# Eight tiles of x: tiles 4 to 7 in one load of 512 KB instead of two of 256 KB

## The edit

The last two loads of x, 256 KB each, become one of 512 KB. Its source is viewed as (partition, chunk, 2 tiles x 256), so each piece that lies together in memory stays 2 KB. Tiles 4 to 7 then share one semaphore. Every order of work stays as it was.

```diff
-X_LOADS = [(0, 1), (1, 1), (2, 2), (4, 2), (6, 2)]
+X_LOADS = [(0, 1), (1, 1), (2, 2), (4, 4)]
...
             for k, (i0, n) in enumerate(X_LOADS):
-                rows = x[i0 // CT * P:(i0 // CT + 1) * P, i0 % CT * EMBED:(i0 % CT + n) * EMBED]
-                sp.dma_start(xs[:, i0:i0 + n, :].rearrange("p t e -> p (t e)"), rows).then_inc(x_loaded[k], 16)
+                if n > CT:
+                    rows = x[i0 // CT * P:(i0 + n) // CT * P, :].rearrange("(c p) e -> p c e", p=P)
+                    to = xs[:, i0:i0 + n, :].rearrange("p (c t) e -> p c (t e)", t=CT)
+                else:
+                    rows = x[i0 // CT * P:(i0 // CT + 1) * P, i0 % CT * EMBED:(i0 % CT + n) * EMBED]
+                    to = xs[:, i0:i0 + n, :].rearrange("p t e -> p (t e)")
+                sp.dma_start(to, rows).then_inc(x_loaded[k], 16)
```

## The computation

```python
def reference(x, Wq, Wkv_down, Wk_up, Wv_up, weight):
    xn = _layernorm(x, axis=-1)
    return x + _L0_attn_ref(xn, Wq, Wkv_down, Wk_up, Wv_up) + _L0_ffn_ref(xn, weight)

# attention: q = xn @ Wq; c_kv = xn @ Wkv_down; k = c_kv @ Wk_up; v = c_kv @ Wv_up
#   rope on 12 of the 16 dimensions of q and k, scores * 1/4, causal mask, softmax, @ v
# ffn: x_deq = _quant_dequant(xn); w_deq = _quant_dequant(weight); x_deq @ w_deq.T
#   quant_dequant: blocks of 128 elements, s = max|block| / 448, fp8 e4m3, times s
```

## Baseline

| what | before |
|---|---|
| time, median of 3 (range) | 55.2 us (55.12 to 55.28) |
| profiled execution, its own time | 55.37 us |
| its span, slowest core (all cores) | 53.5 us (52.7 to 53.5) |
| busy share PE / DVE / ACT / POOL | 90% / 80% / 76% / 72% |
| chain that ended last | PE 43%, DVE 27%, DMA 12%, ACT 7% |
| loads of x: issue to landing | 256 KB: median 6.5 us; 128 KB: 2.7 us |
| granted TensorE clock | 0.986 to 1.0 of full speed |

### Its profile

One profiled execution on the slowest core, in us unless ns is written; L12 is line 12 of the kernel. 1 busy time (PEld: TensorE's weight loads), 2 busy tenths in 40 slices (PEclk: granted clock), 3 DMA queues, 4 the chain that ended last, 5 costly groups with the idle time before them and its releaser, 6 DMA issues.

```text
span 53.5 us, 1740 instructions; the slowest of 8 cores (52.7 to 53.5 us)
## 1 busy us (share of the span) xinstructions
PE 48.4 (90%) x641; PEld 32.8 (61%) x641; DVE 42.9 (80%) x141; ACT 40.6 (76%) x86; POOL 38.4 (72%) x91
## 2 busy tenths in 40 slices
PE   4999959999997999999999999999999999999700
PEld 2334748999975687847466446465457487779200
DVE  3449709999989999998999999999999892366330
ACT  1987784488479699499699558999998999997100
POOL 4789500023898999795999929999799997298900
PEclk9999999999999999999999999999999999999996
DMA  0699494000000000000000000000000000000053
GB/s 0 130 285 101 133 281 135 1 0 0 0 6 0 0 12 0 0 12 0 12 0 0 0 0 0 0 12 0 0 0 0 0 12 0 0 0 12 0 127 69
DMA packets 2264, 1.79 MB, mean 34 GB/s; under 512 B 1232, under 2 KB 1872, under 8 KB 2256
## 3 DMA queue, kind: packets, MB, share of 16 engines
q1 hardware_dynamic: 1152, 1.26, 11.2%
q10 hardware_dynamic: 1104, 0.43, 3.0%
HBM read 1.43 MB, written 0.26 MB: 32 GB/s over the span
## 4 chain that ended last, share of the span: by engine, by line
PE 43%; DVE 27%; DMA 12%; ACT 7%; issue 2%; SPq 1%; POOL 1%; DVEq 0%; ACTq 0%
DVE block_max L938 21%; DMA xs<-x 12%; PE ps L1194 10%; PE ps L1079 10%; PE ps L1172 4%; PE ps L1123 4%; PE ps L1071 3%; DVE amax L481 2%; ACT probs L799 2%; PE ps L1095 2%; ACT qk L534 2%; PE ps L1226 2%; SPq L565 1%; PE ps L1205 1%; POOL split L493 1%
## 5 line engine op out<-in xcount | busy, mean ns | idle before, releaser
L938 DVE TENSOR_REDUCE block_max<-ps 128x2 f32<-128x512 f32 (+1 forms) x40 | 22.7, 631 | 0.0
L799 ACT ACTIVATE probs<-ps,exp_scale 128x1024 f32<-128x1024 f32 (+1 forms) x20 | 19.8, 1030 | 1.3 <-PE ps L1172 1.0
L1123 PE MATMUL ps<-qk 48*128 48x256 f16 (+1 forms) x80 | 10.8, 260 | 0.0
L1194 PE MATMUL ps<-probs,v_sb 128*17 128x128 f32 (+1 forms) x216 | 10.0, 310 | 0.0
L1172 PE MATMUL ps<-qk 50*128 50x128 f16 (+1 forms) x108 | 7.5, 235 | 0.1
L1123 PEld LDWEIGHTS ps<-qk 48*128 48x128 f16 x80 | 5.1, 94 | 2.9 <-ACT probs L799 0.7
L1194 PEld LDWEIGHTS ps<-probs,v_sb 128*17 128x17 f32 x216 | 5.0, 97 | 2.1 <-issue 0.6
L651 POOL TENSOR_TENSOR summed<-scaled,raised 128x256 f32<-128x256 f32 (+1 forms) x9 | 6.1, 698 | 0.2
L661 POOL TENSOR_TENSOR quantized<-summed,raised 128x256 bf16<-128x256 f32 (+1 forms) x9 | 6.1, 701 | 0.1
L610 POOL TENSOR_TENSOR tabs<-table_sb,both_scales 128x112 f32<-128x112 f32 x4 | 1.4, 372 | 6.5 <-DVE both_scales L878 6.5
L1079 PE MATMUL ps<-wfold,xt_sb 128*128 128x192 f32 x32 | 5.5, 326 | 0.0
(11 more groups left out here) (138 smaller groups left out, 106.2 us busy)
## 6 DMA issues: line engine op xcount, KB each, us to landing
xs<-x SPq DMA_DIRECT2D x3, 256.0 KB, 6.5
xs<-x SPq DMA_DIRECT2D x2, 128.0 KB, 2.7
weights<-wqkv ACTq DMA_DIRECT2D x1, 192.0 KB, 2.9
out<-out_sb ACTq DMA_DIRECT2D x3, 64.0 KB, 1.7
table_sb<-table SPq DMA_DIRECT2D x1, 112.0 KB, 6.5
w_sb<-wffn SPq DMA_DIRECT2D x1, 64.0 KB, 6.2
out<-out_sb SPq DMA_DIRECT2D x1, 32.0 KB, 1.6
out<-out_sb ACTq DMA_DIRECT2D x1, 32.0 KB, 1.6
```

What stands on the lines that cost most here:

```text
L799: nc.scalar.activation(probs[:, k % PR, :, 0:w].rearrange("p (g b) n -> p b g n", b=PAIR_HEADS), ps[:, low:high + 1:high - low, 0:PAIR_HEA ...
L938: nc.vector.tensor_reduce(maxima, scores, axis=AX.X, op=ALU.max)\
L1123: ins = nc.tensor.matmul(words(half, PAIR_HEADS * w)[:, g * w:(g + 1) * w], qk[rows, i // CT, 1, g, q0:q0 + P], qk[rows, u, 0, g, 0:w], st ...
L1194: ins = nc.tensor.matmul(ps[32 * h:32 * h + VC, O_BANK, at:at + n * P], v_sb[:, j + m, h, :], probs[:, k % PR, h, m * n * P:(m + 1) * n * ...
```

## Forecast, written ahead of the run

The prediction took the kernel to wait for x there, first for tiles 2-3 until about 8.0 us, then for the joint load. It added 0.4 us of delay to 55.2 us for 55.6 us, range 55.0 to 56.1 us.

## On the chip

Slower: a run takes 0.74% more time than it did.

The kernel with the joint load takes 55.89 us (median of 7 runs, 55.79 to 55.96) against 55.28 us (median of 7, 55.12 to 55.7) for the kernel before: ratio 1.0074, 95% interval 1.0043 to 1.0104. It is slower by 0.7%. Ratios, mean times and mean spans leave out the executions in which a die fell into a second, slower state, and a ratio is not the quotient of the two medians (1.011 here).

The account below looks back on a forecast made before the run.

Parts of the forecast that it names:

- What bounds the kernel there: Start of the kernel: waits stand on the load of tiles 2-3 until about 8.0 us, then TensorE transposes chunks 1 and 2.
- When the joint load lands: Load of tiles 4-7: lands when the last load did or a little sooner, at 8.9 to 9.3 us.
- What TensorE loses: TensorE ahead of the transposes of chunk 2: stands 0.2 to 0.6 us waiting for the joint load.
- What VectorE loses: VectorE ahead of the statistics of tile 4: stands for a time similar to TensorE's 0.2 to 0.6 us.
- That it reaches the end: Both delays lie ahead of busy stretches of TensorE and VectorE and should reach the kernel's end nearly in full.
- the sum of 0.4 us: Whole kernel: the predicted net delay, added to 55.2 us to give 55.6 us.
- The other side: Tiles 2-3 land earlier, joint load by 8.2 us; all starts about 0.4 us sooner, end 54.8 us; chance of faster 0.17.

## Afterwards

### Why the prediction was right, and where it was off

The main cause: tiles 4-5 became usable only when tiles 6-7 had landed, and TensorE waits for tiles 4-5 ahead of its first projection. With the two loads of 256 KB kept and only that wait made common, the kernel took 1.0076 of the kernel before, and with the load of 512 KB on the same chip 1.0073. Their mean spans rose by 0.47 us with the joint load and by 0.43 us with the wait alone. So the loss is the coarser readiness; the larger transfer by itself accounts for 0.04 us of it, good to about 0.1 us. With the first projection moved ahead of the transposes of chunk 2, and the statistics of tiles 4 and 5 put back a little, the kernel with the 512 KB load stood at 1.0001 (0.9966 to 1.0036) by time, and 0.25 us above the kernel before by mean span.

- *What bounds the kernel there.* The forecast put the load of tiles 2-3 on the path, with TensorE starting at 8.0 us. In the kernel before that holds for the slowest core, which the forecast had read, and for two others by their chains of waits; on the five others the transposes of chunk 1 started behind TensorE's earlier work. The mean landing of tiles 2-3 was 6.5 us, and the mean start of those transposes 7.63 us.
- *When the joint load lands.* The forecast was "when the last one did or a little sooner, at 8.9 to 9.3 us": on the slowest core it landed at 9.07 us; in the mean of the cores at 8.6 us, as the last load had before. The first half is right, the stated time holds for the slow cores only.
- *What TensorE loses.* The forecast was 0.2 to 0.6 us ahead of the transposes of chunk 2. The idle time is there on six of eight cores, 0.20 to 1.25 us long; it is 0.48 us in the mean of all eight and 0.78 us on the slowest, above the stated range. The first projection matmul starts 0.56 us later in the mean. That the mean falls inside the range is partly luck, as two misses offset each other: the forecast took TensorE to be ready for chunk 2 at 8.67 us and the load to land near 9.1 us, and in the mean TensorE was ready near 8.3 us and the load landed at 8.6 us. The delay is shorter than the 0.9 us (7.7 to 8.6) by which tiles 4-5 came later, since they had lain ready before TensorE got to them.
- *What VectorE loses.* A similar delay was forecast to matter as well. It is there (0.72 us on the slowest core), but runs beside TensorE's: with two loads, the shared wait on TensorE alone gave a mean span of 53.49 us and on both engines 53.48 us, against 53.05 us without. Where the projection goes first, with the joint load, the chain of waits passes through the statistics on five of eight cores.
- *That it reaches the end.* From the first projection matmul to the end each core takes 44.3 to 44.7 us in both kernels, so the delay passes in full: mean span +0.59 us. How large the loss is depends on the measure: the ratio gives 0.0074 x 55.28 = 0.41 us, as the sum of 0.4 us had it, and the medians differ by 0.61 us. When the two kernels were timed once more on one chip, the one with the joint load stood 0.40 us higher in mean time and 0.47 us higher in mean span.
- *The other side.* The rival way held that tiles 2-3 land earlier and the joint load by 8.2 us, so that all starts sooner and the kernel gains 0.4 us. The first half came true (6.1 in place of 6.5 us) and was worth nothing, because TensorE took up chunk 1 only at 7.1 to 8.3 us; the second half did not hold, with 8.6 us in the mean.

The Trainium skill (Perfetto Trace Analysis, section DMA Optimizations) has it that splitting transfers may let work start sooner, and names as the case for it that the DMA engines are generally idle. Read backwards, this case's traces agree with the first part: with the two loads joined, the first projection matmul moved from 8.65 to 9.21 us in the mean. The DMA engines were not idle here, though: their mean busy share was 0.83 from 7 to 8 us on the slowest core before, and 0.76 after.

The Trainium skill (DMA: Bandwidth & Descriptors, section Bandwidth) advises to batch transfers to 1 MiB or more for at least 75% of peak, measured on loads that GpSimd issued. Here, at 512 KB on SyncE's queue, joining two overlapping loads brought x in no sooner, 8.6 us in the mean before and after. That page of the Trainium skill (section Why a DMA increments its semaphore by 16 and not by 1) has it that only the full count says that all data has landed. The trace of the slowest core agrees in that both engines, which wait for the full count, stand until the joint load lands at 9.07 us.

### What to carry to other kernels

One transfer is one moment of readiness: before joining loads, look up in the order of work which piece the first consumer needs, and what the last piece of the joint load will make it wait for. Loads that already overlap in flight may gain nothing from being joined; here it saved about 0.45 us of SyncE's issuing, which nothing waited for. A test that settles such a case is to keep the old transfers and make only the wait common. Where the joint load is wanted, work that needs none of it can go ahead of the first wait on each engine; here the move was made on both engines at once and gave back a part of the loss.

### What the runs showed of the hardware that was not expected

- Loads issued 0.47 us apart overlap in flight and do not land at that spacing: on one core of the kernel before, tiles 2-3 landed at 5.5, tiles 4-5 at 7.4 and tiles 6-7 at 8.4 us; on the slowest core at 8.0, 8.6 and 9.3 us. The same transfer of tiles 2-3 took 3.8 to 6.3 us from issue to landing on the eight cores of one execution.
- Over all profiled executions the last of two loads landed at 8.3 to 8.6 us in the mean of the cores, and the joint load at 8.4 to 8.6 us. If the joint one is later by itself, it is by about 0.1 us, which these runs do not resolve.
- The same shared wait cost 0.33% (0.09 to 0.58) by its ratio on one chip and 0.76% (0.52 to 1.01) on another, but its mean span rose by 0.43 us on both (53.05 to 53.48 us and 53.10 to 53.53 us), and its mean time by 0.34 and 0.42 us. So the kernels differ less between the chips than the two ratios do: an effect of half a per cent in the time of the slowest core is best compared side by side, and with the mean span beside it.
- Putting the first projection ahead gave the kernel with two loads nothing (ratio 1.0009), though its first projection matmul started at 8.19 us in the mean in place of 8.65 us. On all eight cores its chain of waits leaves TensorE after the transposes of chunk 2, which the move put back, and goes on by ScalarE's `xt_sb` and `log_var` to VectorE. That the end follows the start of the first projection holds for the order of before, and not for this one.
